# Opening of an attention and feed-forward layer: scaling units, Wp load and bias add moved; order of the three weighing products changed

**Profiler page.** One profiled execution on the slowest core, in us unless ns is written; L12 is line 12 of the kernel. 1 busy time (PEld: TensorE's weight loads), 2 busy tenths in 40 slices (PEclk: granted clock), 3 DMA queues, 4 the chain that ended last, 5 costly groups with the idle time before them and its releaser, 6 DMA issues.

```text
span 833.5 us, 27726 instructions
## 1 busy us (share of the span) xinstructions
PE 775.3 (93%) x11092; PEld 632.5 (76%) x11092; DVE 666.8 (80%) x1548; ACT 676.2 (81%) x868; POOL 662.8 (80%) x428
## 2 busy tenths in 40 slices
PE   5689999999999999999999999999999999999875
PEld 3357777878788788878887777877877778998664
DVE  5798899888987888779878988798788886248984
ACT  5578888888788888988888888888888888877674
POOL 6478888979798898888878988898879799863442
PEclk9699999999999999999999999999999999999987
DMA  7551211213131212131304040312213120000000
GB/s 215 143 135 34 77 48 50 72 41 81 40 82 40 76 47 75 46 76 36 86 8 113 8 112 9 91 30 58 64 41 81 40 79 8 3 2 2 1 26 26
DMA packets 68682, 47.99 MB, mean 58 GB/s; under 512 B 43692, under 2 KB 54028, under 8 KB 68556
## 3 DMA queue, kind: packets, MB, share of 16 engines
q1 hardware_dynamic: 67168, 45.35, 20.9%
q10 hardware_dynamic: 1388, 0.85, 0.4%
HBM read 11.36 MB, written 1.15 MB: 15 GB/s over the span
## 4 chain that ended last, share of the span: by engine, by line
PE 62%; DVE 19%; DMA 6%; issue 5%; POOL 3%; SPq 2%; ACT 2%; ACTq 0%; DVEq 0%; POOLq 0%
PE max_scores L518 11%; PE scoresT L554 10%; PE scoresT L555 9%; PE out_acc L576 6%; PE out_acc L581 6%; DVE max_parts L718 6%; PE out_acc L579 6%; PE misc L492 3%; PE max_scores L846 3%; DMA score_operands<-max_scratch 2%; POOL probs_parts L699 2%; PE misc L502 2%; DMA score_operands<-qk_lo 2%; DVE qk_lo L705 2%; DMA max_scratch<-max_rows 1%
## 5 line engine op out<-in xcount | busy, mean ns | idle before, releaser
L699 POOL TENSOR_TENSOR probs_parts<-probs,probs_parts 128x1024 f16<-128x1024 f32 (+1 forms) x320 | 586.2, 1855 | 91.8 <-ACT probs_parts L678 90.6
L718 DVE TENSOR_REDUCE max_parts<-max_scores 128x1 f32<-128x512 f32 (+3 forms) x578 | 371.0, 653 | 63.6 <-PE max_scores L523 29.8
L671 ACT ACTIVATE probs<-scoresT 128x1024 f32<-128x1024 f32 (+1 forms) x320 | 286.2, 894 | 90.1 <-DVE scoresT L660 50.3
L678 ACT ACTIVATE probs_parts<-probs 128x1024 f16<-128x1024 f32 (+1 forms) x320 | 295.3, 923 | 0.0
L554 PE MATMUL scoresT<-score_operands 128*128 128x256 f16 (+1 forms) x1152 | 261.7, 266 | 6.2 <-DMA score_operands<-max_scratch 6.2
L555 PE MATMUL scoresT<-score_operands 128*128 128x256 f16 (+1 forms) x1152 | 255.0, 266 | 0.0
L576 PE MATMUL out_acc<-v_head,probs_parts 128*128 128x65 f16 x2176 | 235.2, 192 | 2.6 <-POOL probs_parts L699 0.6
L579 PE MATMUL out_acc<-v_head,probs_parts 128*128 128x65 f16 x2176 | 235.5, 192 | 0.0
L581 PE MATMUL out_acc<-v_head,probs_parts 128*128 128x64 f16 x2176 | 234.9, 194 | 0.0
L518 PE MATMUL max_scores<-score_operands 128*128 128x512 f16 (+3 forms) x640 | 216.6, 351 | 19.4 <-DVE max_parts L718 15.4
L576 PEld LDWEIGHTS out_acc<-v_head,probs_parts 128*128 128x128 f16 x2176 | 205.3, 98 | 20.3 <-issue 7.9
(11 more groups left out here) (191 smaller groups left out, 764.2 us busy)
## 6 DMA issues: line engine op xcount, KB each, us to landing
v_head<-v_then_out SPq DMA_DIRECT2D x16, 520.0 KB, 5.1
score_operands<-qk_hi SPq DMA_DIRECT2D x32, 256.0 KB, 3.3
score_operands<-qk_lo SPq DMA_DIRECT2D x64, 128.0 KB, 3.0
score_operands<-qk_hi SPq DMA_DIRECT2D x62, 128.0 KB, 3.1
score_operands<-max_scratch SPq DMA_DIRECT2D x31, 128.0 KB, 2.8
probs<-band_scratch SPq DMA_DIRECT2D x1, 1152.0 KB, 6.0
probs_parts<-band_scratch SPq DMA_DIRECT2D x1, 1152.0 KB, 6.1
x_tokens<-in_L_attn_x_dram SPq DMA_DIRECT2D x4, 256.0 KB, 4.1
```

Of the source, the lines that this page charges most:

```text
L671: act.activation(pr[:, g % NR, 0:n], st[g % 2][:, 0:n], ACT.Exp, scale=exp_scale).then_inc(exp_done, 1)
L678: act.activation(ph[g % 4][:, 0:n], pr[:, g % NR, 0:n], ACT.Copy).then_inc(hi_done, 1)
L699: pool.tensor_tensor(pl[g % 4][:, 0:n], pr[:, g % NR, 0:n], ph[g % 4][:, 0:n], ALU.subtract).then_inc(lo_done, 1)
L718: v.tensor_reduce(dst, src, AX.X, ALU.max).then_inc(mx_reduced, 1)
```

**Old kernel.**

- median of 3 runs: 836.91 us (835.81 to 837.65)
- the profiled execution, its own time: 835.33 us
- the profiled execution, span of the trace: 833.5 us
- TensorE matmuls, busy: 775.3 us (93%), 11092 instructions
- TensorE weight loads: 632.5 us (76%), 11092 instructions
- VectorE busy: 666.8 us (80%)
- ScalarE busy: 676.2 us (81%)
- GpSimd busy: 662.8 us (80%)
- TensorE busy from 23 to 39 us: 11.50 of 16 us, granted clock 0.66
- TensorE busy from 39 to 47 us: 6.68 of 8 us, granted clock 1.00
- TensorE busy from 47 to 55 us: 6.08 of 8 us, granted clock 1.00
- TensorE busy from 200 to 300 us: 97.45 of 100 us, granted clock 1.00

**Task.**

```python
def attn(x, Wq, Wk, Wv, Wp, bp, rel_table):          # T=2048, C=128, H=16 heads, D=64
    bias = rel_table[clip(pos[None, :] - pos[:, None] + 16, 0, 32)]   # one table per head
    q, k, v = x @ Wq[h], x @ Wk[h], x @ Wv[h]        # for each head
    scores = q @ k.T / sqrt(D) + bias[h]             # causal: later keys are masked
    out = softmax(scores) @ v
    return concat_heads(out) @ Wp + bp

x = layernorm(x + attn(x, ...))
x = layernorm(x + fp4_ffn(x, w_gate, w_up, w_down))  # block-quantised, silu gated
```

**Change tried.** Four things are moved. VectorE's units for the weights (`units[:, 1:4]`, `w_units`, `s_p`) come behind the copy of the maxima's row and one more reduction. bp and Wp are loaded by SyncE behind the copy of the row, where ScalarE issued them before. The bias is added in four parts of 512 columns, in slot 3 of heads 2 to 5. In the weighing the product with the low part of the probabilities comes third.

```diff
+BIAS_AT = [(2, 3), (3, 3), (4, 3), (5, 3)]
...
                     pe.matmul(o, ph[b][:, col + P * n:col + P * n + P], v_hi1, start=start, stop=False,
                               skip_group_check=True)
                     start = False
-                    pe.matmul(o, pl[b][:, col + P * n:col + P * n + P], v_hi1, start=False, stop=end,
+                    pe.matmul(o[:, 0:D], ph[b][:, col + P * n:col + P * n + P], v_low, start=False, stop=False,
                               skip_group_check=True)
-                    last = pe.matmul(o[:, 0:D], ph[b][:, col + P * n:col + P * n + P], v_low, start=False, stop=end,
+                    last = pe.matmul(o, pl[b][:, col + P * n:col + P * n + P], v_hi1, start=False, stop=end,
                                      skip_group_check=True)
...
-                    pe.wait_ge(xbp_ready, 1)
+                    pe.wait_ge(xbp_ready, NC4)
...
+        def add_bias(pool, n):
+
+            if n == 0:
+                pool.wait_ge(xt_ready, NC4)
+                pool.wait_ge(small_in, 32)
+            four = xb[:, 4 * n:4 * n + 4, :]
+            pool.tensor_tensor(four, four, bp_sb[:].rearrange("p (o c) -> p o c", o=1).to_broadcast([P, 4, C]),
+                               ALU.add).then_inc(xbp_ready, 1)
+
         def beside_heads(engine, eng, u):
...
+            if engine == "pool" and (h, s) in BIAS_AT:
+                add_bias(eng, BIAS_AT.index((h, s)))
...
             spread_max(sp, 0, 0)
+            sp.dma_start(bp_sb[:], bp.rearrange("(o c) -> o c", o=1).to_broadcast([P, C])).then_inc(small_in, 16)
+            sp.dma_start(wp_sb[:], wp.rearrange("(q p) c -> p q c", p=P)).then_inc(small_in, 16)
             load_v(sp, 0, 0)
...
             pool.memset(wraw, 0.0).then_inc(w_place, 1)
-            pool.wait_ge(xt_ready, NC4)
-            pool.wait_ge(small_in, 32)
-            pool.tensor_tensor(xb[:], xb[:], bp_sb[:].rearrange("p (o c) -> p o c", o=1).to_broadcast([P, NT, C]),
-                               ALU.add).then_inc(xbp_ready, 1)
             for c in range(NC4):
                 v_rest(pool, 0, 0, c)
...
-            act.dma_start(bp_sb[:], bp.rearrange("(o c) -> o c", o=1).to_broadcast([P, C])).then_inc(small_in, 16)
-            act.dma_start(wp_sb[:], wp.rearrange("(q p) c -> p q c", p=P)).then_inc(small_in, 16)
...
-            for n in range(FIRST_ENDS[0] // 2):
+            for n in range(FIRST_ENDS[0]):
                 max_reduce(v, 0, 0, n)
+            max_combine(v, 0, 0, 0)
+            max_reduce(v, 0, 0, FIRST_ENDS[0])
+            keep_max(v, 0, 0, 0)
+            (the two scales e_scale and un_v, and all_scales)
+            max_reduce(v, 0, 0, FIRST_ENDS[0] + 1)
             (the units of the weights, s_p, w_units_ready)
-            for n in range(FIRST_ENDS[0] // 2, FIRST_ENDS[0]):
-                max_reduce(v, 0, 0, n)
-            max_combine(v, 0, 0, 0)
-            max_reduce(v, 0, 0, FIRST_ENDS[0])
-            keep_max(v, 0, 0, 0)
-            (the two scales e_scale and un_v, and all_scales)
-            for n in range(1, IN_FRONT):
+            for n in range(2, IN_FRONT):
                 max_reduce(v, 0, 0, FIRST_ENDS[0] + n)
```

More of the change, by code:

```diff
@@ L1570, in _ @@
             v.wait_ge(consts, V_SET)
-            for n in range(FIRST_ENDS[0] // 2):
+            for n in range(FIRST_ENDS[0]):
                 max_reduce(v, 0, 0, n)
+            max_combine(v, 0, 0, 0)
+            max_reduce(v, 0, 0, FIRST_ENDS[0])
+            keep_max(v, 0, 0, 0)
+            link(v, v.scalar_tensor_tensor(e_scale, bound[:, 0:1], D ** -0.5 * (C / 2.0 ** 15) ** 2, bound[:, 1:2],
+                                        ALU.mult, ALU.mult))
+            link(v, v.scalar_tensor_tensor(un_v, top_x, C / 2.0 ** 15, top_v, ALU.mult, ALU.mult))
+            v.sem_inc(all_scales, 1)
+            max_reduce(v, 0, 0, FIRST_ENDS[0] + 1)
             link(v, v.reciprocal(units[:, 1:4], tops[:, 1:4]))
```

**Estimate beforehand.** The prediction took the opening, where TensorE waits behind VectorE's reductions and the copy of the maxima, as what the change acts on. Its terms -1.4 - 0.1 + 0.3 gave -1.2 us, so 835.7 us, range 833.9 to 837.3 us.

**Outcome.** Run time stayed within half a per cent, down by 0.28%.

Timed side by side, 19 runs each, the changed kernel takes 833.81 us (832.02 to 836.35) and the kernel before 836.35 us (833.59 to 840.01). The ratio is 0.9972 with a 95% interval of 0.9960 to 0.9984: 2.3 us faster (0.0028 x 836), between 1.3 and 3.3.

The account below looks back on a forecast made before the run.

Parts of the forecast that it names:

- The four bias adds: GpSimd, heads 2 to 5: four adds of about 1.13 us, mostly hidden in its waits for ScalarE; cost 0.3 us.
- The strongest way to the slower side: Heads 2 to 5: GpSimd's low parts gate the weighing, all 4.52 us land, 839.9 us; slower by over 0.2% had 0.14.
- The order of the weighing products: Weighing in the heads: reordering the three products takes no load or matmul away; priced at zero.
- The opening: Before the first slot: units moved behind VectorE's reductions gain 1.4 of 1.59 us; bias add gone gives about 0.1 us.
- SyncE as the bound behind the bias add: Opening: SyncE next wants head 1's low part, ready at 45.30 us, so removing the 4.52 us add gives about 0.1 us.

**Why the prediction missed its steps.**

The forecast was a gain of 1.2 us, from 836.9 to 835.7 us; the measured gain is 2.3 us (1.3 to 3.3). The changed kernel's 833.81 us was measured beside 836.35 us for the kernel before; from the forecast's 836.9 us the same ratio, 0.9972, gives 834.6 us, inside the range of 833.9 to 837.3. The outcome that had got the larger chance, within 0.2% of the time before (0.48, against 0.38 for faster by more), did not come: the ratio is 0.28% below one (0.16 to 0.40). The main cause of the measured gain is an opening that is 2.0 us shorter, together with a denser weighing that gives about 1.4 us over the heads; the bias adds, in the place that they got, take about 2.3 us of it back. The direction was foreseen, but that the time came out inside the range is luck: about 2 us too little for the bias adds is made up by 1.4 us that the weighing was not given, 0.5 us more from the opening, and about 1 us of waits for transfers that no term foresaw. Below, the start of a slot is that of ScalarE's exponential in it, counted from the first matmul of the maxima; heads and slots are counted from 0.

- **The four bias adds, priced at 0.3 us.** This is the step that failed most. The reason given was that GpSimd waits 90.6 us in all for ScalarE, 5.7 us a head. A total says nothing about a place. In each of the heads 2 to 5 GpSimd waits 1.6 us one low part ahead of the place of the add, and has one gap of 0.4 us between there and the split of the next weights. The adds, 1.27 us each, stood just behind the long wait. With the adds out of the heads, heads 2 to 5 took 170.10 us instead of 172.36: the price is 2.3 us. With them moved one slot earlier, ahead of the same wait, heads 2 to 5 took 170.47 us and the kernel 831.42 us, the ratio to the kernel before falling from 0.9972 to 0.9935. The strongest way to the slower side, all 4.52 us on the path, was half true.
- **The order of the weighing products, priced at zero.** The argument was that no matmul and no weight load goes away. But TensorE is the limit in the heads, and the spacing of 6,528 matmuls (3 x 2176) is what counts. With the 64-column product in the middle, 24 matmuls take 0.7075 us from first to last start; with it last, as before the change, they take 0.7138. That is 6.3 ns x 272 = 1.7 us if all of it is on the path, and with the old order put back alone the last exponential starts 1.42 us later. Over heads 6 to 15 the four traces with the new order take 430.3 to 430.8 us and the three with the narrow product last 431.5 to 432.5. A third order, in which the same weights also come twice in a row but the narrow product comes last, has the old spacing (0.7137): the place of the narrow product counts, not the repeated weights. Why it counts stays open: this product differs from the others both in its width and in its operand. The timed ratios of these kernels (0.9978 and 0.9982) lie on the slower side as expected, but their intervals overlap the changed kernel's; the size rests on the traces.
- **The opening, priced at 1.4 us for the units and 0.1 us for the bias add.** The whole was 2.04 us at slot 6, so 1.5 was too little, and the split was wrong. With the units alone put back among the reductions, the first slot starts 0.57 us later and slot 6 0.70 us later. It was argued that behind the row the units fill a wait of VectorE almost exactly and hold the last value projections only a little. The row did go out 1.4 us earlier, as reckoned: its write is issued 9.19 us after the first matmul of the maxima, against 10.58 with the units put back. But the reductions behind the units came later, and TensorE does the last value projections behind them and ahead of the first scores. The chain of waits in the changed kernel:

```profile
35.30 0.70 DVE max_parts L719
...
36.13 0.38 PE max_scores L519
36.51 0.67 PE out_acc L503 x12
...
37.40 0.67 PE scoresT L503 x12
38.06 0.11 PE scoresT L555
```

  The copy of the row had landed at 36.6 us, and the first scores started at 37.90, 1.3 us behind it, where the sum had allowed 0.2 us for this delay. So of the 1.4 us only 0.57 reach the first slot. Moving the loads of bp and Wp behind the row had no term in the sum at all. With the units in their old place and everything else changed, the first slot still starts 0.62 us earlier than before the change, and the loads are what is left to explain it. Without that move the units gain nothing: with the units moved but the loads (and the bias add) put back, the copy could be issued only 3.70 us after the write of the row instead of 1.20, and the first slot started 0.29 us later than before the change.
- **SyncE as the bound behind the bias add.** It was argued that head 1's operands wait for VectorE at 45.30 us, so an earlier end of the values' low parts is worth 0.1 us. The start was judged rightly; the pace was not. Issued straight behind the values' load, head 1's operands took SyncE longer. The timelines of SyncE, before:

```profile
44.79 0.64 SPq L438 DMA_DIRECT2D v_head<-v_then_out  x1
45.48 1.14 SPq L386 DMA_DIRECT2D score_operands<-qk_hi  x1
46.66 1.32 SPq L392 DMA_DIRECT2D score_operands<-qk_hi  x1
48.03 1.08 SPq L393 DMA_DIRECT2D score_operands<-qk_hi  x1
```

and after:

```profile
42.04 0.64 SPq L439 DMA_DIRECT2D v_head<-v_then_out  x1
44.34 0.62 SPq L387 DMA_DIRECT2D score_operands<-qk_hi  x1
45.01 0.61 SPq L393 DMA_DIRECT2D score_operands<-qk_hi  x1
45.66 0.68 SPq L394 DMA_DIRECT2D score_operands<-qk_hi  x1
```

  The three issues take 3.54 us (1.14 + 1.32 + 1.08) before and 1.91 us after, the copy of the next part of the maxima follows earlier, and slot 6, which had waited 0.55 us for it, does not wait. In the traces that is where the gain grows from 1.19 us at the first slot to 2.04 us at slot 6. With bias add and loads both back in the opening, slot 6 starts 4.29 us later than in the changed kernel; that run puts back two things, so it does not part the shares: of the 2.04 us the units have 0.70, and 1.34 belong to the loads and the bias add together.

Together, from the traces: opening -2.0, heads 2 to 5 +2.3, heads 6 to 15 -2.1, last exponential 1.9 us earlier. The weighing's spacing explains about 1.0 of the 2.1 us (431.47 - 430.44 with the old order). The other microsecond is two steps. At slot 10 of head 8 the two kernels part by 0.63 us, where TensorE had waited 0.5 us for the low part of an operand before the change and did not wait after it; at slot 6 of head 12 they part by 0.37 us, where it waited 1.7 us for the copy of the maxima before and 1.3 us after. Neither step is tied to a part of the change. Waits of single slots for transfers differ from trace to trace: the two kernels with the changed opening and the old spacing of the weighing differ by 0.7 us over these heads.

The Trainium skill, page "DMA: Bandwidth & Descriptors", section on queues, rings and completion order, says that a DMA engine takes turns between the queue rows it has work for, a packet at a time. The traces fit that: the write of the row on SyncE's queue took 3.70 us to free the copy while Wp was loading on ScalarE's queue, and 1.20 us without.

The Trainium skill, page "TensorE: Matmul & The Clock Gate", section on the back-to-back issue gap, gives N / 2.4 + 2.5 ns at full clock as the gap of isolated matmuls of N columns, and says that in a stream of weight loads and matmuls both set the spacing, with about 81 ns at 128 columns. By the formula three matmuls of 65, 65 and 64 columns take 88 ns, an estimate from that page; the traces, where every matmul has its weight load, show 92.3 ns (0.7075 / 23 x 3) with the new order and 93.1 ns (0.7138 / 23 x 3) with the old one. At 128 columns the chain of waits has 12 such matmuls in 0.67 us, 56 ns each. In this kernel the streams run close to the formula and not at the slower figure, and the measurement decides.

**What to carry to other kernels.**

Work that is moved onto a partly idle engine is priced at its place: look for the wait that stands next in that engine's own order, put the work ahead of it, and do not reckon with the sum of the waits. A small write and its copy can gain nothing from an earlier start if a bulk load on another queue runs beside them: here the write was issued 1.4 us earlier and the first slot did not start earlier until the load was moved too. When work is moved out of a chain, look for what it delays at its new place: here that took 0.8 us of the 1.4 back. In a stretch that TensorE bounds, spacing of a few tenths of a nanosecond for each of thousands of matmuls is as large as a microsecond of rearranged opening.

**What the runs showed of the hardware.**

A stream of matmuls of 65, 64 and 65 columns, three into the same place, takes 0.8 ns less for every three than one of 65, 65 and 64, and loading the same weights twice in a row does not change that (0.7075 us against 0.7138 before the change and 0.7137 us with the low part first, for 24 matmuls). Each weight load is recorded at 96 to 99 ns, yet these matmuls, each with its load, start every 31 ns. SyncE's issue of a transfer took 1.1 to 1.3 us right behind the issue of the values' load of 520 KB, and 0.6 to 0.7 us when 1.7 us lay between. In the kernel with the bias add and the loads back in the opening, where the next copy of the maxima was issued 4.4 us later than in the changed kernel, TensorE was busy 3.80 of 6 us, and the granted clock of the next 4 us was 0.58, between its levels of 1.2 and 2.4 GHz.
